# Recall matmuls of a gated recurrence with their two operands exchanged, and the levels summed by additions

### Which function is being tuned?

```python
def step(carry, inp):                       # one token, all sequences
    M, n, m = carry
    qt, kt, vt, li, lf, op = inp
    m_next = jnp.maximum(lf + m, li)
    i_s = jnp.exp(li - m_next)
    f_s = jnp.exp(lf + m - m_next)          # a decay for every channel
    M = f_s[:, :, None] * M + i_s[:, :, None] * (vt[:, :, None] * kt[:, None, :])
    n = f_s * n + i_s * kt
    h_raw = jnp.einsum('bij,bj->bi', M, qt)
    denom = jnp.maximum(jnp.abs(jnp.einsum('bi,bi->b', n, qt))[:, None], 1e-06)
    h = jax.nn.sigmoid(op) * (h_raw / denom)
    return ((M, n, m_next), h)
```

### What was edited?

The recall's operands change places: the values (128 source tokens x 64 channels) are the weights, and the masked scores of a level's 64 target tokens move. The results come out as channels by target tokens, the two sequences of a pair in the two halves of the partitions. `level_s` keeps 64 target columns for each level. The target decays are made transposed by two more `arguments` for each quarter, and seven additions a quarter put the levels into `acc` at their target tokens. A token's own pair becomes a masked score matrix (`own_s`) and a recall of its own, which `start_acc` copies into `acc`; the products and scores that made it before (`own_products`, `own_scores`, `own_step`) are gone. TensorE turns `acc` back to tokens by channels (`turn_acc`) before the gate. `slots_b` gets a tile of its own, and the order of the calls in the loops changes.

```diff
-U_BANKS = (2, 3, 4, 7)
+U_BANKS = ((2, 3), (4, 7))
@@ tiles
-        level_s = sb("level_s", [P, 2, LEVELS + 1, BQ * P])
-        slots_b = level_s[:, 0, :, :].rearrange("p n t -> p (n t)")
+        own_s = sb("own_s", [P, BQ * P])
+        level_s = sb("level_s", [P, 2, LEVELS, BQ * R])          # R = 64
+        slots_b = sb("slots_b", [P, (GQ - GN) * L1 * HID])
+        Gt = sb("Gt", [P, 2, PQ, LEVELS * R])
@@ GpSimd
-            def own_products(q):
-                ...
-                nc.gpsimd.tensor_tensor(qk[:, qs(q)], qT[:, qs(q)], kT[:, qs(q)], ALU.mult).then_inc(qk_ok, 1)
@@ ScalarE
+            def decay_right(q, b):
+                k = UNITS * q + 3 + b                             # UNITS = 5
+                ...
+                nc.scalar.activation(Gt[:, q % 2, b, :], psum[:, k % 2, 0:LEVELS * R], ACT.Exp).then_inc(G_ok, 1)
+
+            def start_acc(q):
+                act.wait_ge(own_ps, q + 1)
+                ...
+                nc.scalar.activation(acc[:, q % 2, :], psum[:, 5 + q % 2, 0:C], ACT.Copy).then_inc(acc_ok, 1)
@@ ScalarE, order for q = 1, 2, 3
-                for n in range(4):
-                    level_decay(q, n)
-                    if n == 0 and q >= 2:
-                        squares(q - 2)
-                if 1 <= q < Q - 1:
-                    copy_score(q + 1)
+                for n in range(3):
+                    decay_left(q, n)
+                    if n == 1 and q >= 3:
+                        squares(q - 3)
+                for b in range(PQ):
+                    decay_right(q, b)
+                if q < Q - 1:
+                    copy_score(q + 1)
+                start_acc(q)
+            squares(Q - 3)
@@ TensorE
             def score(q):
...
-                    pe.wait_ge(score_ok, q - 1)
+                    pe.wait_ge(acc_ok, q - 1)
@@ arguments(q, n), n = 3, 4 are new
+                    b = n - 3
+                    last = nc.tensor.matmul(psum[:, k % 2, 0:LEVELS * R], phi_t[:, q, b * P:(b + 1) * P],
+                                            consts[:, C_RIGHT:C_RIGHT + LEVELS * R], start=True, stop=True)
+            def recall_own(q):
+                ...
+                        last = nc.tensor.matmul(psum[s * D:(s + 1) * D, 5 + q % 2, b * P:(b + 1) * P],
+                                                vo[:, q * PQ + b, s * D:(s + 1) * D], own_s[:, w:w + P],
+                                                start=True, stop=True)
@@ recall(q, n), for two levels, two pairs and two sequences
-                            last = nc.tensor.matmul(psum[:, U_BANKS[n], j * C + b * P + s * D:
-                                                         j * C + b * P + (s + 1) * D],
-                                                    level_s[:, q % 2, lv, w:w + P], rhs, start=True, stop=True)
+                            last = nc.tensor.matmul(
+                                psum[s * D:(s + 1) * D, U_BANKS[q % 2][lv // 4], at + b * R:at + (b + 1) * R],
+                                v, level_s[:, q % 2, lv, seq * R:(seq + 1) * R], start=True, stop=True)
+            def turn_acc(q):
+                pe.wait_ge(acc_sum, q + 1)
+                ...
+                    last = nc.tensor.transpose(psum[:, turned_bank(q), b * P:(b + 1) * P],
+                                               acc[:, q % 2, b * P:(b + 1) * P], ident)
@@ TensorE, order
             for i in range(1, Q + 1):
+                recall_own(i - 1)
                 for n in range(4):
-                    if i < Q and n < 3:
+                    if i < Q:
                         arguments(i, n)
                     recall(i - 1, n)
-                    if i == Q and n == 1:
-                        transpose_x(3, 0)
-                if i == 1:
-                    score(3)
+                    if n == 1 and i >= 2:
+                        turn_acc(i - 2)
+                if i == Q:
+                    transpose_x(3, 0)
+                if i < Q:
+                    arguments(i, 4)
+                if i + 1 < Q:
+                    score(i + 1)
...
             feed_first(0)
+            turn_acc(Q - 1)
@@ VectorE
+            def own_mask(q):
+                dve.wait_ge(score_ok, q + 1)
+                ...
+                nc.vector.tensor_tensor(own_s[:, :].rearrange("p (b t) -> p b t", b=BQ),
+                                        score[:, q % 2, :].rearrange("p (b t) -> p b t", b=BQ),
+                                        repeated(ident, BQ, P), ALU.mult).then_inc(own_s_ok, 1)
+            def level_u(q, half):                                 # two a quarter: 4 levels, 3 levels
+                dve.wait_ge(u_ps, 4 * q + 2 * half + 2)
+                ...
+            def sum_levels(q):
+                dve.wait_ge(u_read, 2 * q + 2)
+                dve.wait_ge(acc_ok, q + 1)
+                for n in range(LEVELS):
+                    half = P >> (n + 1)
+                    right = acc[:, q % 2, :].rearrange("p (j h w) -> p j h w", h=2, w=half)[:, :, 1, :]
+                    add = nc.vector.tensor_tensor(right, right, ug[:, n, :].rearrange("p (j w) -> p j w", w=half),
+                                                  ALU.add)
+                    if n < LEVELS - 1:
+                        link(add)
+                add.then_inc(acc_sum, 1)
             def gate_out(q):
                 dve.wait_ge(sig_ok, 1)
-                dve.wait_ge(u_read, 4 * q + 4)
-                dve.wait_ge(own_ok, q + 1)
-                link(nc.vector.tensor_reduce(acc[:, :], ug[:, :, :].rearrange("p n c -> p c n"), AX.X, ALU.add))
+                dve.wait_ge(turned_acc, q + 1)
                 nc.vector.tensor_tensor(gated[:, q % 2, :].rearrange("p (b c) -> p b c", b=PQ),
-                                        acc[:, :].rearrange("p (b c) -> p b c", b=PQ),
+                                        psum[:, turned_bank(q), 0:C].rearrange("p (b c) -> p b c", b=PQ),
                                         vo[:, q * PQ:(q + 1) * PQ, P:2 * P], ALU.mult).then_inc(gated_ok, 1)
@@ VectorE, order
             for i in range(1, Q):
-                for n in range(4):
-                    if n < 3:
-                        level_v(i, n)
-                    level_u(i - 1, n)
-                    if n == 0:
-                        own_step(i - 1)
-                gate_out(i - 1)
-                if i == Q - 1:
-                    level_u(i, 0)
-                if 2 <= i:
-                    add_recurrence(i - 2)
-            own_step(Q - 1)
-            for n in range(1, 4):
-                level_u(Q - 1, n)
+                level_v(i, 0)
+                level_u(i - 1, 0)
+                level_v(i, 1)
+                level_u(i - 1, 1)
+                level_v(i, 2)
+                sum_levels(i - 1)
+                if i + 1 < Q:
+                    own_mask(i + 1)
+                if i >= 2:
+                    gate_out(i - 2)
+            level_u(Q - 1, 0)
+            add_recurrence(0)
+            level_u(Q - 1, 1)
+            gate_out(Q - 2)
+            sum_levels(Q - 1)
+            add_recurrence(1)
+            gate_out(Q - 1)
             add_recurrence(Q - 2)
             relu_tokens(0, 0)
-            gate_out(Q - 1)
             relu_tokens(0, 1)
```

More of the change, by code:

```diff
@@ L34 @@
 LEVELS = 7
+COPIED = 3
+R = P // 2
+UNITS = 5
 EPS = 1e-5
@@ L55 @@
 C_SUM = C_ROW + 1
-C_MASK = C_SUM + LEVELS * P
-N_CONST = C_MASK + LEVELS * P
-U_BANKS = (2, 3, 4, 7)
+C_RIGHT = C_SUM + (LEVELS - 1) * P
+C_MASK = C_RIGHT + LEVELS * R
+N_CONST = C_MASK + (LEVELS - COPIED) * R
+U_BANKS = ((2, 3), (4, 7))
 (M_V0, M_F, M_I, M_Q, M_K, M_V, M_O) = range(7)
@@ L90, in shape_constants @@
         half = P >> (n + 1)
[L91 to L96, removed]
+        if n < LEVELS - 1:
+            mid = t // (2 * half) * (2 * half) + half
+            c[:, C_SUM + n * P:C_SUM + (n + 1) * P] = (t < mid) & (r > t) & (r < mid)
+        right = np.arange(P)[np.arange(P) // half % 2 == 1][None, :]
+        start = right // half * half
+        c[:, C_RIGHT + n * R:C_RIGHT + (n + 1) * R] = (r >= start) & (r <= right)
+        if n >= COPIED:
+            at = C_MASK + (n - COPIED) * R
+            c[:, at:at + R] = (r >= start - half) & (r < start)
     e = np.arange(E)
@@ L230, in tower @@
         half = sb("half", [P, 1])
-        qk = norm[:, 2, :]
-        own = sb("own", [P, B])
         rden = sb("rden", [P, B])
@@ L347, in tower @@
         rden_ok = sem("rden_ok")
-        qk_ok = sem("qk_ok")
+        own_s_ok = sem("own_s_ok")
         own_ps = sem("own_ps")
-        own_ok = sem("own_ok")
+        acc_ok = sem("acc_ok")
+        acc_sum = sem("acc_sum")
+        turned_acc = sem("turned_acc")
         ms_ok = sem("ms_ok")
@@ L388, in bank_of, with turned_bank @@
             return 0 if n == 1 else q % 2
+        def turned_bank(q):
+            return U_BANKS[q][0] if q < 2 else 5 + q % 2
         def last_bank(q):
@@ L553, in mask_levels @@
                     gp.wait_ge(u_ps, 4 * (q - 1))
```

(97 more changed lines are left out.)

76 lines of the change are left out of this document (35 added, 41 removed).

### What does the profiler show before the change?

How to read it: one execution, slowest core, us unless ns; L and a number is a source line. 1 busy time by engine, 2 the same in 40 slices (tenths; PEclk the granted TensorE clock), 3 DMA queues, 4 the chain that set the end, 5 groups by cost and what they waited for, 6 DMA issues and landing times.

```text
span 238.0 us, 3875 instructions
## 1 busy us (share of the span) xinstructions
PE 187.1 (79%) x1131; PEld 126.5 (53%) x1136; DVE 176.0 (74%) x453; ACT 109.8 (46%) x289; POOL 132.3 (56%) x191
## 2 busy tenths in 40 slices
PE   0027686399999999999889492959999979986695
PEld 0015475254334344334567461849999979644474
DVE  4355676966939979879667999995499999697333
ACT  2001448647466373452267895351256514355621
POOL 4787733028577968200164767992095995937200
PEclk9999999958999999999999778555999985599999
DMA  3730159000000000000000000000000000000012
GB/s 92 155 111 17 18 188 363 16 3 0 1 0 4 0 0 0 0 3 0 1 0 1 1 3 0 0 0 0 3 0 0 6 0 1 0 3 0 3 25 66
DMA packets 6035, 6.45 MB, mean 27 GB/s; under 512 B 4368, under 2 KB 5120, under 8 KB 5888
## 3 DMA queue, kind: packets, MB, share of 16 engines
q1 hardware_dynamic: 5504, 5.69, 7.7%
q0 software_dynamic: 512, 0.53, 1.1%
HBM read 5.69 MB, written 0.52 MB: 26 GB/s over the span
## 4 chain that ended last, share of the span: by engine, by line
PE 40%; DVE 35%; issue 7%; POOL 6%; ACT 6%; POOLq 2%; DMA 2%; DVEq 0%; ACTq 0%
PE psum L1013 9%; PE psum L1204 8%; DVE acc L1631 5%; PE psum L1037 4%; POOL h L473 3%; DVE work L1568 3%; DVE h L1641 2%; POOL rstd L448 2%; POOLq L526 2%; DVE hid L1477 2%; PE psum L1264 2%; DVE norm L1384 2%; DVE hid L1601 2%; DVE nm L1552 2%; PE psum L1181 2%
## 5 line engine op out<-in xcount | busy, mean ns | idle before, releaser
L1013 PE MATMUL psum<-apart,early 128*128 128x512 f32 x64 | 36.4, 652 | 3.6 <-DVE vs L1417 3.4
L722 ACT ACTIVATE hid<-psum,hidw 128x512 f32<-128x512 f32 x32 | 21.9, 685 | 26.1 <-PE psum L1037 26.1
L1477 DVE TENSOR_TENSOR hid<-psum,hid 128x512 f32<-128x512 f32 x32 | 21.7, 685 | 10.9 <-PE psum L1025 5.4
L1204 PEld LDWEIGHTS psum<-hid,level_s 128*128 128x128 f32 x192 | 28.2, 228 | 2.4 <-issue 1.7
L1204 PE MATMUL psum<-hid,level_s 128*128 128x64 f32 x192 | 27.7, 309 | 1.6 <-DVE norm L1614 1.6
L521 POOL TENSOR_TENSOR slots_a<-routed,shared 128x256 f32 (+1 forms) x32 | 22.3, 729 | 9.2 <-issue 9.2
L445 POOL TENSOR_SCALAR var<-mv 128x4 f32<-128x4 f32 x16 | 3.2, 200 | 41.7 <-DVE mv L1378 41.1
L448 POOL TENSOR_TENSOR rstd<-var,consts 128x4 f32<-128x4 f32 x20 | 20.9, 1047 | 1.7
L1037 PE MATMUL psum<-hid,early 128*64 128x256 f32 x128 | 20.5, 403 | 0.4
L921 PE MATMUL psum<-consts,norm 128*128 128x128 f32 x32 | 7.8, 339 | 15.3 <-DVE norm L1384 11.4
L473 POOL DMA_INDIRECT h<-in_table,tok_sb x16 | 15.7, 982 | 6.6 <-issue 4.1
(11 more groups left out here) (193 smaller groups left out, 443.9 us busy)
## 6 DMA issues: line engine op xcount, KB each, us to landing
routed<-in_routed SPq DMA_DIRECT2D x1, 2048.0 KB, 9.0
consts<-in_consts SPq DMA_DIRECT2D x1, 896.0 KB, 10.0
early<-in_first SPq DMA_DIRECT2D x2, 256.0 KB, 3.6
out<-work SPq DMA_DIRECT2D x4, 128.0 KB, 2.0
gone<-in_pick SPq DMA_DIRECT2D x1, 288.0 KB
h<-in_table,tok_sb POOLq DMA_INDIRECT x16, 2.6
early<-in_w SPq DMA_DIRECT2D x1, 256.0 KB, 3.6
gone<-in_diag SPq DMA_DIRECT2D x2, 112.0 KB
```

Of the source, the lines that this page charges most:

```text
L722: nc.scalar.activation(hid[:, k % 4, :], psum[:, 3 + k % 2, :], ACT.Gelu, bias=hidw[:, W_B1 + k % E:W_B1 + k % E + 1]).then_inc(up_ok, 1)
L1013: nc.tensor.matmul(psum[:, 3 + k % 2, :], first[:, k % E, :], apart[:, k // E, :, :].rearrange("p h c -> p (h c)"), start=True, stop=True) ...
L1204: last = nc.tensor.matmul(psum[:, U_BANKS[n], j * C + b * P + s * D: j * C + b * P + (s + 1) * D], level_s[:, q % 2, lv, w:w + P], rhs, st ...
L1477: nc.vector.tensor_tensor(hid[:, k % 4, :], psum[:, 5 + k % 2, :], hid[:, k % 4, :], ALU.mult).then_inc(weigh_ok, 1)
```

### What were the times without the change?

| what | value |
|---|---|
| time, median of 3 (lowest to highest) | 240.29 us (240.23 to 241.72) |
| span of the profiled execution | 238.0 us |
| PE (TensorE matmul) busy | 187.1 us, 79% |
| PEld (weight load, overlaps PE) busy | 126.5 us, 53% |
| DVE (VectorE) busy | 176.0 us, 74% |
| ACT (ScalarE) busy | 109.8 us, 46% |
| POOL (GpSimd) busy | 132.3 us, 56% |
| chain that ended last | PE 40%, DVE 35%, issue 7%, POOL 6%, ACT 6% |

### Faster or slower?

Slower: a run takes 1.2% more time than it did.

The changed kernel takes 242.8 us in the median (241.2 to 246.3 us), the kernel before 240.29 us (237.7 to 241.7 us) over as many executions. The ratio is 1.0122 with a 95% interval of 1.0083 to 1.0161: slower by 1.2%. (Medians here are over all executions and the ratios leave the disturbed ones out, so the two can differ by some tenths of a per cent.)

What follows compares the result with a forecast made beforehand. TensorE and VectorE alternate from 157 to 213 us, then the last quarter's gate starts a chain through norm and feed-forward net. Saving 3 us at the net's start and 4 us inside, 7 in all, gives 233.5 us, range 227.5 to 240.5.

Steps and rivals of the forecast that it cites:

- the gates of quarters 0 and 1 move one iteration later: On VectorE, a cost named against its saving of about 1.9 us a quarter, with no size of its own.
- the last gate: End of the stage: recall at half clock (10.2 us) and reduction (3.7 us) stand before it; it should come about 10 us earlier.
- 3 us at the start of the net: Feed-forward net starts only some 3 us earlier, since the first residual addition comes later in VectorE's order.
- 4 us inside it: Inside the feed-forward net, 4 us saved, with TensorE's work there limiting what the rest returns.
- The recall of two levels: On TensorE, 0.055 instead of 0.11 us a record at full clock; 56 records a quarter fall from 6.1 to about 3.1 us.
- seven times 0.3 us: On VectorE, seven linked additions of about 0.3 us each come in each quarter, while a reduction of 3.7 us goes.
- forecast of 7 us: Whole kernel: 3 us at the start of the net plus 4 us inside it, 7 us saved in all.
- The rival named in the prediction: Delayed gates, own-mask waits, accumulator turns and longer half clock: net 4 us later, 244 us; slower by over 1%: chance 0.13.

### Why was the prediction wrong?

**The cause of the result.** The changed kernel is 1.2% slower because its gate comes one iteration after the sum it belongs to, and not because of the exchanged operands. With the gate put back into its own iteration, and the exchanged operands, the additions and GpSimd's order kept, the kernel took 232.1 us, 2.8% faster than the kernel before (ratio 0.9723, interval 0.9618 to 0.9827). With the late gate put into the kernel before and its old operands kept, that one took 252.5 us, 5.8% slower. Both runs move other steps with the gate: the squares, the residual additions, one target product and, in the first, the turning of the accumulator. Moving the residual additions alone showed no gain (ratio 1.0125). The squares were never moved alone; in the kernel before with the late gate GpSimd did not wait for quarter 0's squares at all, and the loss was there.

**How a late gate costs time.** Three paths hang on it. First, GpSimd works in program order: quarter 0's output factor, four merges, then quarter 3's masks. It waited 5.7 us for the gate and 2.4 us more for the squares, so the last recall waited 6.4 us for its masks. Second, the turned accumulator lies in a PSUM bank that a later recall overwrites: quarter 2's recall waited 1.9 us for the gate of quarter 0, and with the masks moved ahead the last recall still waited 3.6 us, for the gate of quarter 1. Third, with both the masks and the residual additions moved ahead, the squares, factor and first norm of the net still followed that gate (193.0 us), and the kernel was only level with the kernel before (ratio 1.0045).

**The step that failed.** The prediction forecast 233.5 us, range 227.5 to 240.5. It did say that the gates of quarters 0 and 1 move one iteration later, but put that at nothing in the sum. It followed the last gate instead ("about 10 us earlier") and added 3 us at the start of the net and 4 us inside it. Measured, the last gate came only 2.8 us earlier (209.57 against 212.34 us), the net's first product 3.8 us later (207.0 against 203.1 us) instead of 3 us earlier, and the net itself took 35.9 us instead of 34.9 us, 1 us more instead of 4 us less. What was missing at the start of the net is a question for each engine in program order: GpSimd's factor of quarter 0 stands ahead of quarter 3's masks. The gate came 6.3 us later (183.27 against 176.94 us) and the masks ended 7.0 us later (197.3 against 190.2 us), while in the kernel before they had only 2.5 us to spare before the last recall. The 4 us inside the net showed in no run: with the gate put back the net started 8.8 us earlier and took 35.4 us. Why nothing came back there was not tested.

**What was right.** The direction of the exchange itself was. The recall of two levels fell from 1.73 to 0.61 us at full clock, start to start, where about 0.88 was forecast. The additions took 2.25 us for 3.7 us of reduction in two of the four sums, near the forecast of seven times 0.3 us; in the other two they took 3.45 and 3.61 us. TensorE lost 8.0 us of busy time and VectorE 10.6 us. With the late gate on both sides the changed kernel is about 4% better (1.0122 against 1.0576), but part of that is a norm of the net for which TensorE waits 2.6 us inside the last recall of the kernel with the old operands. With the gate in place the change brings 8.3 us (232.1 against 240.35 us beside it). That this is near the forecast of 7 us is in part luck: the forecast had 3 us at the start of the net and 4 us inside it, and the run has 8.8 us at the start and none inside.

**The rival named in the prediction.** It named delayed gates, waits for the own mask, the two turns of the accumulator and a longer stretch at half clock, with a net 4 us later and 244 us. The delayed gates and the size match, though the prediction gave no working for the 4 us. The turns themselves are short (0.44 us), but the bank that they write is the one behind the waits of 1.9 and 3.6 us. The own mask has a small part: VectorE waited 0.85 us twice for its scores, and the second of these waits, with the mask of 0.69 us behind it, stands right ahead of quarter 0's gate. The longest wait was for GpSimd's level masks, which the prediction did not name.

**The clock.** The windows of the kernel before and of the changed kernel (per stretch: length, busy us of PE, PEld, DVE, ACT, POOL, then the granted clock as a share of 2.4 GHz, the DMA share and GB/s):

```profile
195.00:200.00 5.00, 5.00 (x26) 5.00 (x25) 4.88 (x5) 2.29 (x7) 3.12 (x7) 0.50 0.00 0
...
205.00:210.00 5.00, 4.36 (x45) 2.88 (x44) 2.98 (x11) 3.31 (x8) 4.43 (x9) 0.66 0.00 0
210.00:215.00 5.00, 3.19 (x74) 2.14 (x72) 4.02 (x4) 2.94 (x14) 1.56 (x4) 1.00 0.02 3
```

```profile
190.00:195.00 5.00, 0.91 (x9) 0.42 (x8) 4.08 (x9) 1.61 (x8) 3.50 (x5) 0.79 0.01 2
195.00:200.00 5.00, 2.66 (x36) 2.21 (x38) 0.64 (x2) 0.38 (x4) 4.55 (x9) 0.50 0.00 2
...
205.00:210.00 5.00, 3.71 (x14) 1.88 (x18) 4.30 (x15) 2.87 (x13) 4.06 (x8) 0.51 0.00 0
210.00:215.00 5.00, 2.37 (x38) 1.86 (x37) 2.43 (x13) 2.08 (x6) 4.67 (x10) 0.83 0.02 3
```

A stretch with a share between 0.50 and 1.00 holds both levels, 1.2 and 2.4 GHz. The kernel before is at half clock from about 195 to about 208 us, and TensorE works through the first of these windows at 5.00 of 5.00 us. The changed kernel falls to half clock earlier, at about 193 us (0.79 over 190 to 195 us), after TensorE has gone idle; it is busy 0.91 and 2.66 us of two windows, and back at full clock at about 210 us, with a second, shorter fall before 215 us (0.83). What that cost by itself was not separated: the kernel with the gate put back also has a stretch at half clock, from about 189 us on, and is fast all the same.

### What carries over to other kernels?

When a change moves one step of a pipeline an iteration later, list everything that waits for that step on every engine, and what stands behind those waits in each engine's program order; a shared PSUM bank is one more such line. An engine that is not the bottleneck (GpSimd, 51% busy here) can still set the bottleneck's start through its order. And before a slower result is laid to the new operation, put the new order into the old kernel: here that run lost 5.8% with none of the new operands in it. Put the old order into the new kernel as well: that run showed the gain of 2.8% that the late gate had hidden. A count of the busy time saved would not have told this: the changed kernel's TensorE and VectorE are both less busy, and it is slower.

### What did the runs show of the hardware?

The exchange shortened the recall by more than the forecast's estimate: 16 records with 128 columns of weights took 1.73 us start to start at full clock, and 0.61 us with 64 columns in two halves of the partitions, a factor of 2.8. At half clock the 16 records took 3.3 us before and 0.9 to 1.1 us after. The Trainium skill, in "TensorEngine Tiling (Array Packing)", section Performance Considerations, names this swap of operands with two column tiles for a moving width up to 64. Its table in the section Overview gives up to 2x where a dimension is at most 64. Here the trace shows more than that, 2.8x, for 4-byte operands.

The seven additions were not of one length. In the changed kernel with the masks and the residual additions both moved ahead (chain that ended last, and GpSimd's timeline; L1675 are additions, L533 four merges of expert weights):

```profile
190.21 0.30 DVE norm L1675
190.54 0.30 DVE norm L1675
190.86 0.77 DVE norm L1675
191.66 0.71 DVE norm L1675
```

```profile
190.76 2.91 POOL L533 TENSOR_TENSOR early<-routed,shared 128x256 f32<-128x256 f32 x4 [2.22 <-issue]
```

One addition takes 0.30 us, and 0.71 to 0.77 us as soon as GpSimd's merges run beside it. So in the changed kernel a sum took 2.25 us when GpSimd was quiet and 3.45 and 3.61 us beside merges, while the reduction of the kernel before took 3.68 to 3.77 us, beside merges and with GpSimd mostly idle alike. The Trainium skill says in "SBUF — State Buffer", section Who interferes with whom, that a VectorE instruction with two SBUF inputs contends with GpSimd instructions that read SBUF, and that the reduction does not; the trace agrees. The additions' advantage over the reduction is thus about 1.5 us in a quiet stretch and 0.1 to 0.3 us in a busy one.
